# Two transformer layers on eight cores: routing scatters interleaved with weight casts, and four small changes around the attention

**Profile.** One profiled execution on the slowest core, in us unless ns is written; L12 is line 12 of the kernel. 1 busy time (PEld: TensorE's weight loads), 2 busy tenths in 40 slices (PEclk: granted clock), 3 DMA queues, 4 the chain that ended last, 5 costly groups with the idle time before them and its releaser, 6 DMA issues.

```text
span 2797.4 us, 45528 instructions; the slowest of 8 cores (2748.0 to 2797.4 us)
## 1 busy us (share of the span) xinstructions
PE 2255.9 (81%) x14306; PEld 1146.3 (41%) x14306; DVE 1224.6 (44%) x2399; ACT 1537.5 (55%) x1586; POOL 524.8 (19%) x493
## 2 busy tenths in 40 slices
PE   0231497998858899847779999999999999999997
PEld 0220243444424444423344444444444444444455
DVE  3441232334412221139975555555554555544533
ACT  1441332323302222335528888888888877888871
POOL 2427200000023444423300111111111111111110
PEclk9995798999978999979999999999999999999999
DMA  9650898787478878768851121211113132222235
GB/s 196 234 166 0 90 119 160 139 153 140 91 241 281 275 247 242 213 194 258 257 147 39 45 52 37 54 44 51 41 49 82 46 79 57 75 60 59 74 110 172
DMA packets 165198, 354.49 MB, mean 127 GB/s; under 512 B 60631, under 2 KB 77015, under 8 KB 161006
## 3 DMA queue, kind: packets, MB, share of 16 engines
q0 software_dynamic: 36224, 127.03, 23.4%
q1 hardware_dynamic: 113774, 197.30, 23.1%
q10 hardware_dynamic: 14976, 27.27, 2.6%
HBM read 396.56 MB, written 123.81 MB: 186 GB/s over the span
## 4 chain that ended last, share of the span: by engine, by line
PE 63%; DMA 14%; DVE 7%; issue 5%; ACT 3%; DVEq 3%; another core or an unknown queue 3%; SPq 1%; POOL 0%; ACTq 0%; POOLq 0%
PE pbH L1199 14%; PE pbH L1148 9%; PE pbH L1187 9%; PE pbH L761 8%; DMA wsl<-wb,widx 6%; DMA xt<-x 5%; PE pbH L1160 4%; PE pbH L572 4%; PE pbH L612 3%; PE pbH L1172 3%; PE pbH L601 3%; PE pbH L616 2%; DMA x1d<-xt 2%; DVE x1r L913 1%
## 5 line engine op out<-in xcount | busy, mean ns | idle before, releaser
L1244 ACT ACTIVATE sexp<-pbH,ebs 128x1024 bf16<-128x1024 f32 x1024 | 1071.7, 1113 | 203.1 <-PE pbH L1187 173.7
L1199 PE MATMUL pbH<-sexp,va 128*128 128x512 bf16 x2048 | 526.1, 379 | 1.3 <-DVE raw L1303 1.1
L761 PE MATMUL pbH<-wsl,xgT 128*128 128x512 bf16 x1280 | 311.2, 400 | 63.1 <-DMA wsl<-wb,widx 61.0
L1187 PE MATMUL pbH<-qx,kx 64*128 64x512 bf16 x2048 | 315.7, 381 | 14.6 <-ACT sexp L1244 13.4
L1148 PE MATMUL pbH<-xn,wqk_b 128*128 128x256 bf16 x2048 | 266.5, 273 | 36.1 <-issue 18.8
L774 ACT CAST yb<-pbH 128x1024 bf16<-128x1024 f32 x80 | 81.0, 1012 | 335.7 <-PE pbH L761 332.7
L1199 PEld LDWEIGHTS pbH<-sexp,va 128*128 128x128 bf16 x2048 | 195.1, 98 | 143.7 <-issue 12.4
L1148 PEld LDWEIGHTS pbH<-xn,wqk_b 128*128 128x128 bf16 x2048 | 182.2, 97 | 159.7 <-issue 140.6
L1308 DVE RECIPROCAL rec<-rec 128x128 f32<-128x128 f32 x256 | 240.8, 942 | 5.1 <-DMA rec<-raw 5.1
L761 PEld LDWEIGHTS pbH<-wsl,xgT 128*128 128x128 bf16 x1280 | 126.8, 102 | 214.7 <-issue 94.8
L797 DVE COPY xgT<-pbH 128x1024 bf16<-128x1024 bf16 x80 | 55.3, 691 | 326.5 <-PE pbH L748 326.5
(11 more groups left out here) (196 smaller groups left out, 2603.6 us busy)
## 6 DMA issues: line engine op xcount, KB each, us to landing
xt<-x SPq DMA_DIRECT2D x64, 512.0 KB, 6.4
wb<-Wr POOLq DMA_DIRECT2D x16, 2048.0 KB, 30.6
yd<-yb ACTq DMA_DIRECT2D x80, 256.0 KB
x1d<-xt SPq DMA_DIRECT2D x32, 512.0 KB, 5.5
x1p<-x1d SPq DMA_DIRECT2D x32, 512.0 KB
x1f<-x1r SPq DMA_DIRECT2D x32, 512.0 KB, 5.5
xr<-x1f SPq DMA_DIRECT2D x64, 256.0 KB, 3.6
rec<-raw SPq DMA_DIRECT2D x128, 128.0 KB, 2.2
```

The source lines that it names most:

```text
L761: m = e.matmul(out=K.pb[2 * (i % 2) + half][:], lhsT=K.xgT[:, i % 4, kg, :], rhs=K.wsl[:, i % NS, kg * 1024 + half * 512:kg * 1024 + half ...
L1187: m = e.matmul(out=K.pb[2 * (t % 3) + half][:], lhsT=K.kx[rows, u % 2, lay, jb * 128:(jb + 1) * 128], rhs=K.qx[rows, u % 2, lay, c * TC:(c ...
L1199: m = e.matmul(out=K.pb[6][:], lhsT=K.va[:, (u // 2) % 2, jb, u % 2, 64 * h:64 * h + 128], rhs=K.sexp[:, t % 4, half * 512:half * 512 + 51 ...
L1244: e.activation(out=K.sexp[:, t % 4, :], in_=K.pbH[t % 3][:, 0:1024], func=AF.Exp, bias=K.ebs[:, u % 2, 4 * h + c:4 * h + c + 1]).then_inc( ...
```

**Old kernel.**

| what | value |
|---|---|
| time, three runs | 2794.51, 2832.07 (median), 3056.04 us |
| time of the profiled execution | 2799.16 us |
| its span on the slowest core (core 2) | 2797.4 us |
| spans of the eight cores | 2748.0 to 2797.4 us |
| busy: PE, ACT, DVE, POOL | 81%, 55%, 44%, 19% |
| chain that ended last: PE, DMA, DVE, issue | 63%, 14%, 7%, 5% |
| casts `wb<-Wr`, each from issue to landing | 30.6 us |
| loads `xr<-x1f`, each from issue to landing | 3.6 us |

**Computes.**

```python
# layer 0: layer norm, query-only fast-weight branch (w0, w1, w2), mixture of experts
xn = _layernorm(x, axis=-1)
x = x + _L0_attn_ref(xn, ...) + _L0_ffn_ref(xn, ...)
...
    raw_scores = jnp.einsum('bsd,ed->bse', u, centroids)          # 16 experts
    s = jax.nn.softmax(raw_scores + expert_biases, axis=-1)
    topk_vals, topk_idx = jax.lax.top_k(s, TOP_K)                  # two per token
    ...
    return u + routed + shared
# layer 1: layer norm, attention with 16 heads of 64, ternary linear map
xn = _layernorm(x, axis=-1)
x = x + _L1_attn_ref(xn, ...) + _L1_ffn_ref(xn, ...)
...
    sim = jnp.einsum('bhid,bhjd->bhij', q, k)
    attn = jax.nn.softmax(sim, axis=-1)
    out = jnp.einsum('bhij,bhjd->bhid', attn, v)
    return out @ w_out
```

**Patch.** Layer 0: the 64 scatters are no longer all issued ahead of the first cast. Each is held by `p_h`, four of them follow one cast, and the read of `invd` moves from token tile 16 to tile 28 of 32. Attention: a key or query piece's squares are made after both fills of the bank have been evicted; GpSimd writes the ones beside the values, which VectorE wrote before the first fill, and loads `wo_b` behind them; the stores of `x1f` are awaited by SP and ScalarE inside the attention instead of by SP ahead of the fence (tiles are reordered in memory so that what is still being stored is not overwritten); the old residual has four buffers instead of two, the normalised heads two instead of four; one bound (`b`) comes one pair of fills earlier at the beginning; and ScalarE runs a logarithm ahead of the first bound.

```diff
 def pool_setup
-    for n in range(NT):
-        for k in range(2):
-            e.indirect_dma_start(out=K.invd[:, :], out_offset=bass.IndirectOffsetOnAxis(ap=K.posx[:, k, n:n + 1], axis=0),
-                                 in_=K.toki[:, n:n + 1], in_offset=None).then_inc(K.i_sc, 16)
-    for x in range(NE):
-        wait(e, K.p_h, 4 * x - 8)
-        e.dma_start(out=K.wb[tok(x), :]..., in_=K.Wr[tok(x), :]...).then_inc(K.wcast, 16)
+    for s in range(2 * NT):
+        wait(e, K.p_h, s - 8)
+        if s % 4 == 0:
+            x = s // 4
+            e.dma_start(out=K.wb[tok(x), :]..., in_=K.Wr[tok(x), :]...).then_inc(K.wcast, 16)
+        e.indirect_dma_start(out=K.invd[:, :], out_offset=bass.IndirectOffsetOnAxis(ap=K.posx[:, s % 2, s // 2:s // 2 + 1], axis=0),
+                             in_=K.toki[:, s // 2:s // 2 + 1], in_offset=None).then_inc(K.i_sc, 16)
 def sp_layer0
-        if j == 16:
+        if j == NT - 4:
             e.wait_ge(K.i_sc, 16 * 2 * NT)
             e.dma_start(out=K.inv[:], in_=K.invd...).then_inc(K.i_in, 16)
 def sp_combine
-    for j in range(8):
-        e.wait_ge(K.xf_st[j], 16 * NT // 8)
 BEGIN
-BEGIN += ... [[("v", 0, j), ("v", 0, j + 1)] for j in (2, 4, 6)] + [[("b", 0)]]
-BEGIN += [[("v", 0, j), ("v", 0, j + 1)] for j in range(8, 16, 2)]
+BEGIN += ... [[("v", 0, j), ("v", 0, j + 1)] for j in (2, 4)] + [[("b", 0)]]
+BEGIN += [[("v", 0, j), ("v", 0, j + 1)] for j in range(6, 16, 2)]
 def pool_attn
-    e.dma_start(out=K.wo_b[:], ...).then_inc(K.w_o, 16)
+    e.memset(K.va[:, :, :, :, 64:128], 1.0).then_inc(K.o_one, 1)
     for m in range(4 * NU):
+        if m == 1:
+            e.dma_start(out=K.wo_b[:], ...).then_inc(K.w_o, 16)
         e.wait_ge(K.v_rec, m + 1)
-        if 4 <= m < 32:
-            e.wait_ge(K.oh_st[c], 16 * u)
+        if 2 <= m < 32:
+            e.wait_ge(K.oh_st[(m - 2) % 4], 16 * ((m - 2) // 4 + 1))
...
-            out = K.oh[rows, c, :] if u < 8 else K.xn[rows, u - 8, cols(c)]
+            out = K.oh[rows, m % 2, :] if u < 8 else K.xn[rows, u - 8, cols(c)]
 def sp_attn
-        if i >= 2:
-            e.wait_ge(K.v_fill, NFILL[OUTS[i - 2] + (1,)] + 1)
-        e.dma_start(out=K.xr[:, i % 2, :], in_=K.x1f[...]).then_inc(K.xr_in[i % 2], 16)
+        if i >= 4:
+            e.wait_ge(K.v_fill, NFILL[OUTS[i - 4] + (1,)] + 1)
+        e.dma_start(out=K.xr[:, i % 4, :], in_=K.x1f[...]).then_inc(K.res_in[i % 4], 16)
...
-            if i + 2 < len(OUTS):
-                old(i + 2)
+            if i + 4 < len(OUTS):
+                old(i + 4)
...
     for f in FIRST:
         evicted(f)
-    for i in range(2):
+    for j in range(8):
+        e.wait_ge(K.xf_st[j], 16 * NT // 8)
+    for i in range(4):
         old(i)
 def pe_attn
-    e.wait_ge(K.v_one, 1)
     for f in FIRST:
+        if f == ("sk", 0, 0):
+            e.wait_ge(K.v_one, 1)
...
     e.wait_ge(K.v_fill, len(FIRST))
+    e.wait_ge(K.o_one, 1)
 def act_attn
     e.wait_ge(K.v_one, 1)
+    e.activation(out=K.lnc[:, 0:1], in_=K.onesf[:, 0:1], func=AF.Ln)
+    e.drain()
+    for j in range(8):
+        e.wait_ge(K.xf_st[j], 16 * NT // 8)
     bias(0)
 def dve_attn
-            if j >= 4:
-                e.wait_ge(K.p_fill, NFILL[STATS[j - 4]] + 1)
-            e.drain()
-            e.tensor_tensor(out=K.sqs[:, j % 4, :], in0=x, in1=x, op=ALU.mult).then_inc(K.v_sq, 1)
...
+    def square(f):
+        _, u, c = f
+        x = (K.kx if f[0] == "k" else K.qx)[:, u % 2, 0, c * 256:(c + 1) * 256]
+        j = NSTAT["s" + f[0], u, c]
+        if j >= 4:
+            e.wait_ge(K.p_fill, NFILL[STATS[j - 4]] + 1)
+        e.drain()
+        e.tensor_tensor(out=K.sqs[:, j % 4, :], in0=x, in1=x, op=ALU.mult).then_inc(K.v_sq, 1)
+
+    def every(fills):
+        for f in fills:
+            evict(f)
+        for f in fills:
+            if f[0] in ("k", "q"):
+                square(f)
...
-    e.memset(K.va[:, :, :, :, 64:128], 1.0)
...
-    for f in FIRST:
-        evict(f)
+    for fills in BEGIN:
+        every(fills)
     for k in range(NR):
-        for f in ROUND[k]:
-            evict(f)
+        every(ROUND[k])
```

More of the change, by code:

```diff
@@ L188, in alloc @@
             r("ut", [128, 4, 1024], F32)
-            r("x1r", [128, 8, 1024], F32)
             r("xrt", [128, 4, 1024], BF16)
@@ L198, in alloc @@
             r("c1", [128, NT], F32)
+            r("x1r", [128, 8, 1024], F32)
     with contextlib.ExitStack() as s2:
         p = lambda n, s, dt: tile(s2, "left", n, s, dt)
[L201 to L205, removed]
         p("sqs", [128, 4, 256], BF16)
@@ L211, in alloc @@
         p("ebs", [128, 2, 8], F32)
+        p("pairsel", [128, 128], BF16)
+        p("kx", [128, 2, 2, 2048], BF16)
+        p("qx", [128, 2, 2, 2048], BF16)
+        p("va", [128, 2, 16, 2, 192], BF16)
+        p("wo_b", [128, G, 1024], BF16)
+        p("sexp", [128, 4, 1024], BF16)
         p("raw", [128, 2, 2, 512], F32)
         p("rec", [128, 2, 512], F32)
-        p("oh", [128, 4, 512], BF16)
+        p("oh", [128, 2, 512], BF16)
         p("ohl", [128, G, 512], BF16)
-        p("xr", [128, 2, 512], F32)
+        p("xr", [128, 4, 512], F32)
         p("xo", [128, 4, 512], F32)
-        p("pairsel", [128, 128], BF16)
         p("wqk_b", [128, 2, G, 256], BF16)
@@ L227, in alloc @@
     D.update(sems(nc, st, "a_u v_cb v_st a_sq v_sp a_xr p_tx a_tx p_ff v_ff"))
-    D.update(sems(nc, st, "w_o v_one ohl_in p_fill v_fill p_sim a_ex p_av v_raw v_rec o_oh v_sq v_prod a_lnc a_cb"))
+    D.update(sems(nc, st, "w_o o_one v_one ohl_in p_fill v_fill p_sim a_ex p_av v_raw v_rec o_oh v_sq v_prod a_lnc a_cb"))
     for n, k in (("x_in", XR), ("xn_st", 4), ("x1_st", XR), ("ws_in", 2),
                  ("xg_in", 6), ("wl", NS), ("y_st", 4), ("wg_in", 8), ("wg_st", 2),
-                 ("y_in", YR), ("x1_in", YR), ("xf_st", 8),
-                 ("w_qk", 2), ("w_v", 2), ("kx_sw", 2), ("qx_sw", 2), ("sums_in", 2), ("oh_st", 4), ("xr_in", 2), ("xo_st", 4)):
+                 ("y_in", YR), ("res_in", YR), ("xf_st", 8),
+                 ("w_qk", 2), ("w_v", 2), ("kx_sw", 2), ("qx_sw", 2), ("sums_in", 2), ("oh_st", 4), ("xo_st", 4)):
         D[n] = [st.enter_context(nc.semaphore(f"{n}{j}")) for j in range(k)]
@@ L266, in pool_setup @@
     e.wait_ge(K.v_pos, 1)
-    for n in range(NT):
-        for k in range(2):
-            e.indirect_dma_start(out=K.invd[:, :], out_offset=bass.IndirectOffsetOnAxis(ap=K.posx[:, k, n:n + 1], axis=0),
-                                 in_=K.toki[:, n:n + 1], in_offset=None).then_inc(K.i_sc, 16)
-    for x in range(NE):
-        wait(e, K.p_h, 4 * x - 8)
-        e.dma_start(out=K.wb[tok(x), :].rearrange("p (a b) -> (p a) b", b=2048), in_=K.Wr[tok(x), :].rearrange("p (a b) -> (p a) b", b=2048)).then_inc(K.wcast, 16)
+    for s in range(2 * NT):
+        wait(e, K.p_h, s - 8)
+        if s % 4 == 0:
+            x = s // 4
+            e.dma_start(out=K.wb[tok(x), :].rearrange("p (a b) -> (p a) b", b=2048), in_=K.Wr[tok(x), :].rearrange("p (a b) -> (p a) b", b=2048)).then_inc(K.wcast, 16)
+        e.indirect_dma_start(out=K.invd[:, :], out_offset=bass.IndirectOffsetOnAxis(ap=K.posx[:, s % 2, s // 2:s // 2 + 1], axis=0),
+                             in_=K.toki[:, s // 2:s // 2 + 1], in_offset=None).then_inc(K.i_sc, 16)
     e.wait_ge(K.wcast, 16 * NE)
@@ L833, in load @@
     def load(n):
-        e.dma_start(out=K.x1p[:, n % YR, :], in_=K.x1d[tok(n), :]).then_inc(K.x1_in[n % YR], 16)
+        e.dma_start(out=K.x1p[:, n % YR, :], in_=K.x1d[tok(n), :]).then_inc(K.res_in[n % YR], 16)
     def store(n):
@@ L909, in combine @@
             e.scalar_tensor_tensor(out=K.ut[:, n % 4, :], in0=K.y1[:, n % YR, :], scalar=K.g1[:, n:n + 1], in1=K.ut[:, n % 4, :], op0=ALU.mult, op1=ALU.add)
-            e.wait_ge(K.x1_in[n % YR], 16 * (n // YR + 1))
+            e.wait_ge(K.res_in[n % YR], 16 * (n // YR + 1))
             wait(e, K.xf_st[n % 8], 16 * (n // 8))
@@ L998 @@
     BEGIN.append([f_, s_])
-BEGIN += [[("v", 0, 0), ("sq", 0, 6)], [("v", 0, 1), ("sq", 0, 7)]] + [[("v", 0, j), ("v", 0, j + 1)] for j in (2, 4, 6)] + [[("b", 0)]]
-BEGIN += [[("v", 0, j), ("v", 0, j + 1)] for j in range(8, 16, 2)]
+BEGIN += [[("v", 0, 0), ("sq", 0, 6)], [("v", 0, 1), ("sq", 0, 7)]] + [[("v", 0, j), ("v", 0, j + 1)] for j in (2, 4)] + [[("b", 0)]]
+BEGIN += [[("v", 0, j), ("v", 0, j + 1)] for j in range(6, 16, 2)]
 ROUND = rounds()
@@ L1057, in pool_attn @@
 def pool_attn(K, e):
-    e.dma_start(out=K.wo_b[:], in_=K.wout.rearrange("(kg p) m -> p kg m", p=128)).then_inc(K.w_o, 16)
+    e.memset(K.va[:, :, :, :, 64:128], 1.0).then_inc(K.o_one, 1)
     for m in range(4 * NU):
         u, c = m // 4, m % 4
+        if m == 1:
+            e.dma_start(out=K.wo_b[:], in_=K.wout.rearrange("(kg p) m -> p kg m", p=128)).then_inc(K.w_o, 16)
         e.wait_ge(K.v_rec, m + 1)
-        if 4 <= m < 32:
-            e.wait_ge(K.oh_st[c], 16 * u)
+        if 2 <= m < 32:
+            e.wait_ge(K.oh_st[(m - 2) % 4], 16 * ((m - 2) // 4 + 1))
         for h in range(2):
```

(17 more changed lines are left out.)

**Outcome.** Faster: a run takes 4.5% less time than it did.

The changed kernel takes 2668.55 us (median of 4 runs, 2663.74 to 2673.14). Against the kernel before, the ratio is 0.9553 with a 95% interval of [0.9523, 0.9582], which is about 125 us off the 2799 us of the execution profiled before.

A forecast was written before the change was run, and what follows sets the result against it. The prediction held layer 0 bound first by ScalarE's gate-copy waits, not TensorE or VectorE. Gains of 64 (84.3 less about 20), 6, 8 and 2 us sum to 80 off 2799: 2720 us, range 2680 to 2790.

The forecast's parts named there:

- later squares: In the attention's rounds, where TensorE is 95% busy and seldom waits for an eviction, making squares later gives 2 us.
- Layer 0 gives 64 us: In layer 0, removing ScalarE's 84.3 us of gate-copy waits during the scatter burst, less about 20 given back, leaves 64 us.
- Three casts at once and the scatters behind them give back 20 us: In layer 0, early casts and nine scatters fill queues from 213 us, delaying token-tile stores and loads: about 20 us lost.
- The beginning of the attention gives 6 us: Between combining and attention, the awaited store (2.98 us) and the ones (3.47 us) leave the path: 6 us.
- The end gives 8 us: At the kernel's end, TensorE waits for old residuals; four buffers give back part of the 14 us: 8 us.
- The way to the other side: In layer 0, copies wait 92 us behind three casts; smaller gains leave 2785 us, no change; within 2% had chance 0.25.

**Why the prediction was right in direction and too small.**

The prediction said 2720 us, in a range of 2680 to 2790, and faster. Faster was right; the time, 2668.55 us, lies below the range. The largest error is in one term, the later squares, which were given 2 us and gave 42. The main cause of the outcome is that the 64 scatters no longer stand in one burst ahead of the expert casts: with that burst put back (and the read of the scattered numbers with it) the kernel took 2744.4 us, 76 us more. The second is that VectorE no longer makes the squares between the two evictions of a PSUM bank: alone in the kernel before, this brought it to 2754.3 to 2757.5 us, 42 us less, since the bank comes free earlier and the next fill starts at once (2.73 us from fill to fill in one round before, 2.49 after).

- **Layer 0 gives 64 us.** The size was near (65 us at the end of layer 0 in the traces, 76 us in time), but the step to it was not. The prediction held that ScalarE's 84.3 us of waits for its gate copies, which it saw on one core, were the price, since "all of it lies on the path". Cores 4 to 7 had 2.1 us of such waits and still ended layer 0 at 770 to 778 us, beside 784 to 793 on the others. There the price was another: on core 4 the DMA engines were 0.09 busy during the burst, seven casts came within 15 us behind it, and VectorE then waited 111.8 us for token tiles. The two costs overlap. With the burst kept but three casts put ahead of it, cores 0 to 3 still stood still and the kernel took 2726 to 2744 us; with the scatters spread but the casts held until some 297 us, no core stood still, layer 0 ended at 772 to 782 us everywhere, and the kernel took 2735 us. The change removes both, which one core's chain of waits could not show. So the waits were a true price on half of the cores, and that the size fits the other half is luck: their 52 to 67 us came from a cost that the prediction did not have.
- **Three casts at once and the scatters behind them give back 20 us.** The prediction took this off for loads and stores that queue behind the early casts. There is such a wait after the change: 36.44 us of the slowest core's chain are a load of a token tile at 338 us, and VectorE waits 21.5 to 35.5 us for these loads on the eight cores. That is less than what cores 4 to 7 waited before (107.9 to 111.8). No run shows the 20 us as a term by itself.
- **The beginning of the attention gives 6 us.** Without the awaited store and the ones on the path it gave 7.6 (from 9.8 to 2.2 us between the last ternary matmul and the first fill).
- **The end gives 8 us**, by four buffers for the old residual. TensorE's idle time in the last 33 or 34 us went from 14.1 to 3.5 us, so 10.6. The four buffers were not tried alone; that the loads left the end of the chain points to them.
- **Later squares give 2 us.** This is the step that failed: the term was mis-sized by 40 us, for the squares moved alone gave 42. "Seldom waits for an eviction" was read from shares and from the largest waits. In the list of waits of the kernel before, the price stands in short pieces: TensorE waiting to start a key or query fill (`L1148`) or the matmul over the squares (`L1152`), us in total, times, longest.

```profile
PE pbH L1148 <- issue: 18.8, 103, 0.3
...
PE pbH L1152 <- issue: 9.5, 39, 0.3
PE pbH L1148 <- DVE mxc L1271: 7.0, 21, 0.5
```

  With 1.5 us more before the matmuls over the squares these are 36.8 us. Those put down to "issue" belong to the eviction as well, as far as one round shows: there the eviction ended at 1705.94 us and the fill started at 1706.19. With the squares moved alone some 4 us of the 36.8 are left, and of the 18.8 only 0.2. So about 33 of the 42 us are found; where the rest lies was not followed. Waits of 0.2 us, 167 of them over 512 rounds, make one of the large terms.
- **The way to the other side** held that the gate copies would wait behind three casts for 92 us as they did behind the scatters. In the changed kernel they waited 2.1 to 7.5 us on every core beside the first casts, so these casts do not hold ScalarE up.

The terms that were measured alone, 76 and 42, and those read from the traces, 7.6 and 10.6, add up to 136 us, more than the 125 measured; the slowest core's span in the changed kernel differs by some 10 us from one execution to the next, and no single term is known better than that.

**What to carry to other kernels.**

Where a queue feeds bulk transfers, a burst of small ones ahead of them can have two prices, as here: engines that wait at once, and loads that meet the late bulk afterwards. Look at the DMA share during the burst, and at a core that seems unharmed, before the visible wait is called the price. "DMA: Bandwidth & Descriptors" of the Trainium skill has in "Rules for kernel authors" that a transfer is best issued early and its semaphore awaited late; the casts here agree with the first half: held until some 297 us, they made the kernel 66 us slower. In a loop of hundreds of rounds, put the eviction that frees a buffer ahead of everything that the same engine could do later, and count gaps of a tenth of a microsecond times their number.

**What the runs showed of the hardware.**

A burst of 64 scatters of 128 elements, issued by GpSimd every 1.27 us, slowed TensorE and ScalarE of the same core, on cores 0 to 3 far more than on 4 to 7. In the kernel with the scatters put back, TensorE on core 1 started one small matmul about every 3 us while the burst ran, where core 4 of the kernel before did 16 in 1.27 us. First core 1 with the scatters put back, then core 4 of before:

```profile
227.73 0.26 PE L438 MATMUL pbH<-identb,gmat 128*16 128x128 bf16 x1 [3.15 <-issue]
...
251.61 0.27 PE L438 MATMUL pbH<-identb,gmat 128*16 128x128 bf16 x1 [3.09 <-issue]
...
311.40 1.91 ACT L421 COPY gT<-pbH 16x1024 bf16<-16x1024 bf16 x2 [87.96 <-remote]
```

```profile
219.29 1.27 PE L438 MATMUL pbH<-identb,gmat 128*16 128x128 bf16 x16
219.99 1.91 ACT L421 COPY gT<-pbH 16x1024 bf16<-16x1024 bf16 x2 [1.73 <-PE pbH L438]
```

The waits of the gate copies came back in every kernel with the burst in it (79.7 to 93.0 us on cores 0 to 3 with the scatters put back, 33.2 to 85.1 with three casts ahead) and in none without (at most 7.5). Why these four cores are hit, and once core 6 with 18.3 us, no run here tells.
